# Routing inside the attention, and two sorted sets in place of one set and a dense batch

## The chip, the cores and the metric

One core of a Trainium2 chip runs the whole program. The metric is the device time of one execution in microseconds (us), the median over the runs shown; smaller is better. PE is the matmul engine, DVE the vector engine, ACT the scalar engine, POOL GpSimd, SP the engine that issues most DMAs.

## What is computed

Two pre-norm layers on x of 4 batches, 1024 tokens, 128 channels. Layer 0: causal attention with 16 heads of 8 channels, then a 128 x 128 circulant map (the Fourier layer) with a bias. Layer 1: causal attention with small shared head weights, then a mixture of 8 experts of which each token uses 2. The end, cut from the reference:

```
x = x + _L0_attn_ref(_layernorm(x), W_qkv, W_out)
x = x + _L0_ffn_ref(_layernorm(x), w_freq_real, w_freq_imag, bias)
x = x + _L1_attn_ref(_layernorm(x), Wq, Wk, Wv, Wu, bu)
x = x + _L1_ffn_ref(_layernorm(x), wg1, bg1, wg2, w_in, w_out)
...
g = gelu(xt @ wg1 + bg1); logits = g @ wg2
top_vals, top_idx = jax.lax.top_k(softmax(logits), 2)
h = gelu(einsum('nd,edh->enh', xt, w_in)); o = einsum('enh,ehd->end', h, w_out)
y = einsum('ne,end->nd', gates, o)
```

## The kernel before, in words

All of x stays in SBUF as 32 tiles of 128 tokens (8 per batch). **Attention** is 32 groups: 2 layers x 4 batches x 4 groups of 4 heads. For a group, PE computes scores twice. First query rows by key columns, from which DVE takes row maxima (`block_max`, L1312); POOL makes the shift (L1188), which PE transposes (L639), DVE copies (L1373) and SP sends into the rows of `q_rows` by DMA (L549). Then 36 "units" of shifted scores by keys (L662), which ACT exponentiates out of three PSUM banks (L970), POOL masks on the diagonal (L1208) and PE multiplies with the values (L685). The last copy of a group's outputs is L1003.

Every engine runs its own instruction stream, and the order is written out by hand: `LINES` (L128) is a table of strings, one letter per step. `u` is a unit, `r` a score, `v` a product with values, `H` a shift, `O` an output transpose, `c` a copy, `w` the load of rows of a later group, and `x` the next step of a list made by `steps_between` (L196): normalising, projecting, splitting into bfloat16 parts, mixing (output projection) of the batches between the groups. All five engines walk `ORDER` and take the steps that concern them, so a letter's place sets what each engine does behind what. Behind the loop over `ORDER` each engine has a last part for the experts.

**The experts.** Batches 0 and 3 are dense: for each of 8 experts PE makes the hidden layer of all tokens (L821), ACT its Gelu (L1073), PE the output (L830), and DVE adds it times the gate (`combine`, L1510). Batches 1 and 2 are sorted as one set of 16 tiles. After the attention DVE picks two experts per token, PE counts ranks (`ranks`, L842 to L845), DVE turns these into slots (`route`), POOL writes each token's row to its two slots of a DRAM buffer with 32 indirect DMAs (L1271), and SP loads the buffer back (L557) once all have landed. The buffer has 10 chunks of 4 tiles, each tile for one expert. Per chunk: PE transposes (`sorted_turn`, L857), DVE copies (L1571), PE makes the hidden layer with the weights in `tile_in` (L871), ACT Gelu (L1132), PE the output with `tile_out` (L884), DVE copies it out (L1576), SP stores it to DRAM (L569). POOL copies the hidden weights of a tile's expert to `tile_in` (L1281 reads the expert's number into a register, L1282 copies), ACT those of the output (L1117). At last POOL gathers each token's two outputs with 32 indirect DMAs (L1288) and DVE adds them (`join`, L1588), between the combines of batch 3. Batch 3's own normalising and gate lie among the dense experts of batch 0.

At the load of rows for group 4, SP also clears the whole DRAM buffer (L539, L540) and loads the expert weights (L541, L542).

Of the kernel before, what the change touches and what calls it, by code (L numbers as in the profile page):

```python
# [5 lines left out]
FP32 = mybir.dt.float32  # L6
# [41 lines left out]
FIRST_SORTED, SORTED = 1, 2  # L48
PICKS = 2
SORT_T = SORTED * TT  # L50
CHUNK = 4
CHUNKS = (SORT_T * PICKS + E - 1 + CHUNK - 1) // CHUNK
SLOT_TILES = CHUNKS * CHUNK
LOADS = CHUNKS // 2
C_BEFORE, C_ONES, C_IOTA, C_ALL = C_END + np.cumsum([0, P, P, SLOT_TILES])

BACK = ((0, 3), (3, 6), (6, 9), (9, 12), (12, 15), (15, 16))
DENSE = (0, B - 1)
# [50 lines left out]
def masks_before(n, pb):  # L109
# [31 lines left out]
    "uvruruuvuruuvruuruvcxruuvOuruuvvruuuvcruruuvruruuvuruurvuuHuvruruuvuruuwr",  # L141
    "uuvruuvruruuvcruuurvuOuruuvvruuuvcruruuvruruuvruuxxuuuvuHuruvuuuvruruwv",
    "uuruvrxuuvcruuuruOuuruvrxuruuvvuruuvcxrxruuvruuuvruruxxuvruruuvuruuruuHuvruwrvvr",
    "uuuvcruuruxxuuuvuuOuurxuvuvururuuvcurxuuvruruuvxuruxruvururuuvruuxruvHuwvrrvxxr",
    "uuvcruxOxuruxxruuvruruuxruurvxuvuruxxruruvcuxxxxruruvxurxuruuvxuruxruuvHuuxruruvuruuvruwr",
    "uuvuvruruuvcruuurvuOuruuvvruuuvcruruuvruruuvruuxxuuuvuHuruvuxuuvruruuw",
    "uruuuruurvuvxruuruvcruuOuuxrvuruxruuvruvuruvcruxxruuvruruuvuruuvHuurruvuruuwvr",
    "uuuvruvruuruvcruuuOuruvuruurvuvruuuvcruruuvruruuvruuxxuuuvuuHruvuuuwvrrvvx",
    "uuruvcuruuruOuuruvrurxuuvurvuruuxvcrxruuvruuxxruvruruuvruuxruruvuHuuxrurxuvuruw",
    "uvruvuruuruvcruuxOxuruuvruurxxuruvuvruurxxruuvcruxxxxxruuruvurxuuvHuuvxruruxuvruruuvuwr",  # L150
    "uxruruuvuruvruuuvcruuruvOuruuvvruuuvcruruuvruuxxuuuvuHuruvuuuvruruuvuwr",
    "uuvruvxuruuvcruuruOuuruvrxuruuvvuruuvcxrxruuvruuuvruruuvruuxruvHxuuurruuuruwvr",
    "uuruvvuruuvcruruuvOuruuvvruuuvcruruuvruuruvuruuruvuruuxxuuuvuuHruvuuwrvvrxvc",
    "uuruOuururuuuvrxuruuvuruvrxuurxvcruuuvruruxxuvruruuvururuuvuruxHuurruvuruwxr",
    "uuvruvxuruuruvcruuxrxuruvuruxrxuuvruvuruxxruruuvcruxrurxuvxxuHuuvruruuvuruuvrxuruuv",
# [1539 lines left out]
```

## Time and profile before

| | us |
|---|---|
| median of 3 runs | 1140.07 (1139.12 to 1143.2) |
| the profiled execution | 1141.76 |
| its span, first to last instruction | 1140.0 |
| PE busy in the span | 1047.8 |
| DVE busy | 878.4 |
| ACT busy | 761.4 |
| POOL busy | 508.8 |
| last attention output copied, until | 939.06 |
| first turn of a sorted chunk | 1030.59 |

The attention runs until about 939 us; what follows is the experts. A busy PE is not a PE at its peak, and a mean share hides that the two parts have different limits, so the rows are read by stretch.

### The profile page before, as it was taken

How to read it: one execution, taken by the hardware profiler on the slowest of the kernel's cores; microseconds unless marked ns; L12 is line 12 of the kernel's file. 1: busy time of each engine (PE TensorE's matmuls, PEld its weight loads, DVE VectorE, ACT ScalarE, POOL GpSimd, SP SyncE). 2: the span in 40 equal slices, each digit the busy share in tenths (PEclk: the TensorE clock that was granted, in tenths of full speed). 3: DMA queues.
4: the chain of work that ended last, by engine and by line, in shares of the span. 5: the costliest groups of instructions: out<-in, count | busy, mean ns of one | idle time of the engine just before them, and what ended most of it. 6: DMA issues, size and time to landing. Idle time of an engine off the chain costs nothing.

```text
span 1140.0 us, 26306 instructions
## 1 busy us (share of the span) xinstructions
PE 1047.8 (92%) x9641; PEld 506.4 (44%) x9641; DVE 878.4 (77%) x1353; ACT 761.4 (67%) x1413; POOL 508.8 (45%) x858
## 2 busy tenths in 40 slices
PE   4689599999999999999999999999999988988996
PEld 2334133433344343443344343444334426668875
DVE  7788679988898888888998989998989706433244
ACT  3138468877778878787877878787887773234521
POOL 3416242225365326562635644644523563373273
PEclk9669889999999999999999999999999999898999
DMA  4412721111111211121111211121111000015222
GB/s 118 134 59 58 223 72 40 37 30 30 30 30 58 58 30 30 30 91 32 46 34 30 86 29 30 30 57 57 30 35 26 2 1 1 24 52 140 65 52 79
DMA packets 49172, 59.64 MB, mean 52 GB/s; under 512 B 10467, under 2 KB 28131, under 8 KB 48995
## 3 DMA queue, kind: packets, MB, share of 16 engines
q1 hardware_dynamic: 46130, 53.03, 16.2%
q0 software_dynamic: 2048, 4.20, 1.3%
q8 instruction: 76, 1.25, 0.5%
q10 hardware_dynamic: 864, 0.74, 0.4%
q14 instruction: 54, 0.43, 0.1%
HBM read 38.01 MB, written 22.02 MB: 53 GB/s over the span
## 4 chain that ended last, share of the span: by engine, by line
PE 70%; DVE 9%; ACT 6%; issue 5%; DMA 3%; POOL 3%; SPq 2%; ACTq 1%; POOLq 0%; DVEq 0%
PE psum L685 22%; PE psum L662 14%; PE psum L630 10%; DVE block_max L1312 4%; PE psum L627 4%; ACT probs L970 4%; PE psum L821 3%; PE psum L648 3%; PE psum L705 3%; PE psum L716 2%; PE psum L830 2%; PE psum L695 2%; POOL x_sorted L1271 2%; PE psum L884 2%; PE psum L871 2%
## 5 line engine op out<-in xcount | busy, mean ns | idle before, releaser
L970 ACT ACTIVATE probs<-psum 128x512 f32<-128x512 f32 x1152 | 615.0, 603 | 200.1 <-PE psum L662 198.6
L1312 DVE TENSOR_REDUCE block_max<-psum 128x8 f32<-128x1024 f32 x576 | 673.7, 1218 | 79.6 <-PE psum L630 75.2
L662 PE MATMUL psum<-q_rows,k_rows 50*128 50x512 bf16 (+3 forms) x1536 | 326.3, 329 | 22.0 <-DMA q_rows<-shift_t 13.9
L685 PE MATMUL psum<-probs,vg 128*32 128x512 f32 (+3 forms) x3072 | 326.4, 502 | 6.1 <-ACT out_t L1003 3.8
L630 PE MATMUL psum<-k_rows,q_rows 48*128 48x128 bf16 (+2 forms) x2560 | 266.3, 266 | 11.8 <-DVE block_max L1312 8.6
L1208 POOL TENSOR_SCALAR_AFFINE_SELECT probs<-probs 128x512 f32<-128x512 f32 (+1 forms) x320 | 172.7, 545 | 225.2 <-ACT probs L970 216.4
L662 PEld LDWEIGHTS psum<-q_rows,k_rows 50*128 50x128 bf16 x1536 | 105.1, 94 | 188.0 <-ACT probs L970 134.7
L630 PEld LDWEIGHTS psum<-k_rows,q_rows 48*128 48x128 bf16 x2560 | 119.1, 95 | 148.0 <-DVE block_max L1312 55.0
L685 PEld LDWEIGHTS psum<-probs,vg 128*32 128x32 f32 x3072 | 63.4, 108 | 109.4 <-issue 76.5
L1188 POOL CAST shift<-low 128x32 bf16<-128x32 f32 x32 | 6.7, 209 | 235.9 <-DVE low L1321 235.9
L1073 ACT ACTIVATE probs<-psum 128x1024 f32<-128x1024 f32 x32 | 32.7, 1024 | 75.2 <-PE psum L821 75.2
L627 PE MATMUL psum<-mask 64*128 64x512 bf16 (+1 forms) x512 | 76.6, 335 | 1.1 <-DVE block_max L1312 1.0
L1510 DVE SCALAR_TENSOR_TENSOR x<-psum,probs,x 128x128 f32<-128x128 f32 x128 | 34.5, 343 | 54.3 <-PE psum L830 54.3
L1226 POOL TENSOR_SCALAR xn<-x,mv,rstd 128x128 f32<-128x128 f32 x88 | 68.9, 800 | 0.1
L830 PEld LDWEIGHTS psum<-w_out,probs 128*128 128x128 f32 x512 | 59.4, 192 | 6.7 <-issue 6.0
L821 PE MATMUL psum<-v,w_in 128*128 128x512 f32 x128 | 59.3, 608 | 2.3 <-DVE x L1327 1.5
L830 PE MATMUL psum<-w_out,probs 128*128 128x128 f32 x512 | 59.4, 275 | 0.0
L1271 POOL DMA_INDIRECT x_sorted<-qk,block_max x32 | 31.6, 987 | 43.6 <-DVE block_max L1548 34.2
L1384 DVE RECIPROCAL rden<-psum 128x32 f32<-128x32 f32 x32 | 11.4, 358 | 42.3 <-PE psum L648 41.6
L1288 POOL DMA_INDIRECT q_rows<-y_sorted,block_max x32 | 32.0, 1001 | 24.9 <-DMA y_sorted<-xn 15.5
L1003 ACT ACTIVATE out_t<-psum 128x512 f32<-128x512 f32 x64 | 39.2, 612 | 3.4 <-PE psum L685 3.4
L705 PE MATMUL psum<-xn_t,w 128*128 128x512 f32 x64 | 37.1, 680 | 3.5 <-ACT xn_t L970 3.1
(159 smaller groups left out, 864.4 us busy)
## 6 DMA issues: line engine op xcount, KB each, us to landing
k_rows<-k_split SPq DMA_DIRECT2D x378, 32.0 KB
q_rows<-q_split SPq DMA_DIRECT2D x63, 96.0 KB
q_split<-parts SPq DMA_DIRECT2D x21, 256.0 KB
k_split<-parts SPq DMA_DIRECT2D x21, 256.0 KB
q_rows<-q_split SPq DMA_DIRECT2D x63, 64.0 KB
q_rows<-x_sorted SPq DMA_DIRECT2D x4, 512.0 KB, 6.6
out<-x SPq DMA_DIRECT2D x4, 512.0 KB, 4.0
q_rows<-q_split SPq DMA_DIRECT2D x63, 32.0 KB
```

The source lines that it names most:

```text
L627: nc.tensor.matmul(blocks[:, :, upper], m.mask[tile, j, :], m.mask[tile, 2 + j, upper].unsqueeze(1).broadcast_to([ROW_TILE, 4, P - ROW_TIL ...
L630: done = nc.tensor.matmul(m.psum[:, bank, col:col + w], m.q_rows[rows_of(e, False), buf, pair, i * P:(i + 1) * P], m.k_rows[rows_of(e, Fal ...
L662: done = nc.tensor.matmul(m.psum[:, bank, col:col + w], m.k_rows[rows_of(e, True), buf, pair, kb * P:(kb + 1) * P], m.q_rows[rows_of(e, Tr ...
L685: done = nc.tensor.matmul(m.psum[32 * hh:32 * hh + 32, OUT_BANK, q0 % BANK:q0 % BANK + w], m.vg[:, n % 2, kb, hh, :], m.probs[:, (n * len( ...
L705: done = nc.tensor.matmul(m.psum[:, bank, :], weight, m.xn_t[:, half * BANK:(half + 1) * BANK], start=True, stop=True)
L821: done = nc.tensor.matmul(m.psum[:, 2 * j + half, :], m.w_in[:, e, j * P:(j + 1) * P], m.xn_t_all[:, DENSE[k], half * BANK:(half + 1) * BA ...
L830: done = nc.tensor.matmul(m.psum[:, bank + t // 4, (t % 4) * P:(t % 4 + 1) * P], m.hidden[:, 2 * (e % 2) + j, t * P:(t + 1) * P], m.w_out[ ...
L970: nc.scalar.activation(out, m.psum[rows, UNIT_AT[number % UNIT_DEPTH], 0:columns], function, **more).then_inc(bank_read, 1)
L1208: nc.gpsimd.affine_select(out=tiles, in_=tiles, compare_op=ALU.is_ge, fill=0.0, base=0, pattern=pattern, channel_multiplier=-1).then_inc(m ...
L1226: done = nc.gpsimd.tensor_scalar(m.xn[:, t, :], m.x[:, n, :], m.mv[:, n, 0:1], m.rstd[:, n:n + 1], ALU.subtract, ALU.mult)
L1271: nc.gpsimd.indirect_dma_start(m.x_sorted, bass.IndirectOffsetOnAxis(ap=m.index[:, k, t:t + 1], axis=0), m.rows[:, t, :], None, bounds_che ...
L1312: nc.vector.tensor_reduce(out, blocks, axis=AX.X, op=ALU.max).then_inc(ring_read, 1)
```

## The change

- The sorted batches are 0, 1 and 2, in two sets: batches 0 and 1 (16 tiles, 10 chunks) and batch 2 (8 tiles, 6 chunks). Only batch 3 stays dense. So 16 chunks in place of 10, and 8 dense expert steps in place of 16.
- Gate, logits, picking of experts, rank count and slots of both sets are steps of `ORDER` (`routing`), letters `x` inside the attention: for the first set behind the mixing of batch 1 (group 25, counting from 0), for the second behind that of batch 2 (group 30). To make room the preparation of layer 1 moves earlier in the table, in groups 12 to 21. Picking uses two maxima and no pairwise comparison; the rank count has bfloat16 operands.
- The 16 rows of the first set are normalised (`normed`) and scattered (`scatter`, two indirect DMAs each) by POOL as steps of `ORDER` too; all 16 stand ahead of the third batch's mixing, in groups 26.7 to 29.3. The second set is scattered by POOL after the attention.
- SP loads the first set's chunks during the last groups. It also loads the hidden weights of each tile from DRAM into one of three `tile_in` buffers (`load_in`: a register read and a DMA per tile) where POOL copied them from SBUF.
- Batch 3's statistics, turn, gate and logits lie among the chunks (`LATE_AT`, and behind `move_out` of chunks 0 to 2 on DVE).
- The clearing of the DRAM buffers moves from group 4 to groups 9, 10, 13 and 14 (`CLEARED_AT`), in halves.
- POOL's gathers and DVE's joins cover 24 tiles in nine pieces (`BACK`, `JOIN_AFTER`).

```diff
-FIRST_SORTED, SORTED = 1, 2
+SETS = ((0, 2), (2, 1))
+SET_CHUNKS = [(PICKS * n + E - 1 + CHUNK - 1) // CHUNK for n in SET_TILES]
+FIRST_SCATTERS = 16
+OUT_BUFFERS = 4
+IN_BUFFERS = 3
-DENSE = (0, B - 1)
+JOIN_AFTER = ((0, 1), (2,), (3,), (4,), (5, 6), (7,), (8,), ())
+LATE_AT = {4: 0, 5: 1, 6: 2, 7: 3}
...
-    "uvruruuvuruuvruuruvcxruuvOuruuvvruuuvcruruuvruruuvuruurvuuHuvruruuvuruuwr",
+    "uvruruuvuruuvruuruvcxruuvOuruuvvruuuvcruruuvruruuvuruurvuuHuvruruuvuruuwxx",
...
-    "uvvuuuvcuuuvOxuuuuuuuuuuvuvxuuvcuuuvxuvuuxvuuvuuxuuvuuuuxxvvvcOxxxxxxxxx",
+    "uuvuvuuvcuuuvOuuuvvuuuvcuuuvuuuuvuuuuvuuuuvuuuuvuuuvvvcOxxx",
...
+def routing(k):
+    return [("gate", k), ("logits", k), ("pick", k, 0), ("pick", k, 1), ("pick", k, 2), ("gexp", k), ("pick", k, 3), ("ranks", k),
+            ("route", k, 0), ("route", k, 1), ("route", k, 2), ("route", k, 3)]
...
-    for b in range(B - 1):
-        steps += mixing(1, b)
-    last = mixing(1, B - 1)[:-2]
-    steps += [("gate", 0), ("gate", 1)] + last[:2] + [("logits", 0), ("logits", 1)] + last[2:]
-    return steps
+    steps += mixing(1, 0) + mixing(1, 1) + routing(0) + [("normed", 0, n) for n in range(SET_TILES[0] // 4)]
+    scatters, third = [("scatter", 0, t) for t in range(SET_TILES[0])], mixing(1, 2)
+    steps += scatters[:FIRST_SCATTERS] + third[:3] + scatters[FIRST_SCATTERS:] + third[3:] + routing(1)
+    return steps + mixing(1, B - 1)[:3]
...
-                        sp.dma_start(m.x_sorted[0:B * T, :], every).then_inc(m.cleared, 16)
+                        if n in CLEARED_AT[k]:
...
-            sp.wait_ge(m.scattered, 16 * SORT_T * PICKS)
+            def load_in(c):
+                k = CHUNK_SET[c]
+                sp.wait_ge(m.tiles_known, k + 1)
+                for t in range(CHUNK):
+                    at = CHUNK_IN_SET[c] * CHUNK + t
+                    e = sp.value_load(m.sets[k].tile_expert[:, at:at + 1], min_val=0, max_val=E - 1)
+                    sp.dma_start(m.tile_in[c % IN_BUFFERS][:, t, :],
...
             for c in range(CHUNKS):
+                if c + IN_BUFFERS < CHUNKS:
+                    sp.wait_ge(m.sorted_made, c + 1)
+                    load_in(c + IN_BUFFERS)
+                if c > 0:
+                    store_sorted(sp, m, c - 1)
+                if c == LOAD_SECOND:
+                    sp.wait_ge(m.scattered[1], 16 * PICKS * SET_TILES[1])
...
+                    for n in range(SET_CHUNKS[0] // 2, LOADS):
+                        load_sorted(n)
...
-                pe.wait_ge(m.tile_in_made, CHUNK * (c + 1))
+                pe.wait_ge(m.tile_in_loaded[c % IN_BUFFERS], 16 * CHUNK * (c // IN_BUFFERS + 1))
...
+            def scatter(k, t):
+                r = m.sets[k]
+                for pick in range(PICKS):
+                    at = pick * r.n + t
+                    nc.gpsimd.indirect_dma_start(r.x_sorted, bass.IndirectOffsetOnAxis(ap=r.index[:, at:at + 1], axis=0), r.rows[:, t, :], None,
+                                                 bounds_check=r.tiles_all * P - 1, oob_is_err=False).then_inc(m.scattered[k], 16)
...
+            second = m.sets[1]
+            pool.wait_ge(values_done, past(NB * GROUPS_ALL))
+            pool.wait_ge(rstd_ready, past(at_norm(3, SETS[1][0]) + 1))
+            norm_rows(second, range(second.n))
```

**Where instructions move.** POOL, before: behind the last mask of the attention stand the normalising of the sorted rows (L1264), the 32 indirect DMAs (L1271) and then the copies of weights.

```order
L1208 AFFINE_SELECT probs<-probs 128x2x256 x2
L1208 AFFINE_SELECT probs<-probs 128x4x128
L1264 TENSOR_SCALAR qk<-x,mv,rstd 128x128 x16
L1271 DMA x_sorted<-qk,block_max 5120x128 x32
L1281 TENSOR_LOAD block_max
L1281 ISA x2
L1282 ISA
L1282 COPY out_t<-w_in 128x256
```

POOL, with the change, in groups 26 to 28: masks are L1293 now, the rows L1252, the scatters L1259, the shift L1273 and L1275, the value copy L1247.

```order
L1252 TENSOR_SCALAR qk<-x,mv,rstd 128x128 x8
L1259 DMA x_sorted<-qk,parts 5120x128 x2
L1293 AFFINE_SELECT probs<-probs 128x2x128 x2
L1273 CAST shift<-low 128x2x16
L1275 TENSOR_TENSOR shift<-low,shift 128x2x16
L1293 AFFINE_SELECT probs<-probs 128x2x256 x2
L1293 AFFINE_SELECT probs<-probs 128x4x128
L1247 COPY vg<-v 128x32x8
L1259 DMA x_sorted<-qk,parts 5120x128 x2
L1293 AFFINE_SELECT probs<-probs 128x2x128 x2
L1293 AFFINE_SELECT probs<-probs 128x2x256
L1259 DMA x_sorted<-qk,parts 5120x128 x2
```

The scatters stand between masks in pairs, and twice eight stand together ahead of a shift. Nothing of them is left behind the attention but the 16 of the second set.

ACT, before, at the end of the attention: one switch to Gelu for the gates of three batches, then the rest of the attention needs no exponentials (the next switches belong to the experts).

```order
L970 ACTIVATE probs<-psum 128x512 x6
L970 ACT_TABLE_LOAD
L970 ACTIVATE gate_g<-psum,bg 128x512
L970 ACTIVATE gate_g<-psum,bg 64x512
L1003 ACTIVATE out_t<-psum 128x512
L970 ACTIVATE raw<-psum 128x512 x2
L975 ACTIVATE logits<-psum 128x4x4x8
```

ACT, with the change, at the routing of the first set in group 25 (L1044 is L970 of before, L1146 and L1147 are the gates' exponentials):

```order
L1044 ACT_TABLE_LOAD
L1044 ACTIVATE gate_g<-psum,bg 128x512
L1044 ACT_TABLE_LOAD
L1044 ACTIVATE probs<-psum 128x512 x2
L1049 ACTIVATE logits<-psum 128x4x4x8
L1044 ACTIVATE probs<-psum 128x512 x9
L1146 ACTIVATE parts<-parts 128x128
L1147 ACTIVATE parts<-parts 128x16
L1044 ACTIVATE probs<-psum 128x512 x5
L1044 ACTIVATE parts<-psum 128x136
```

There is a switch to Gelu and one back, and again at the second set.

SP, before, behind the last shift of the attention: five loads of sorted rows, then stores.

```order
L549 DMA q_rows<-shift_t 2x16x128 x4
L557 DMA q_rows<-x_sorted 128x8x128 x4
L557 DMA k_rows<-x_sorted 128x8x128
L560 DMA out<-x 128x8x128
L569 DMA y_sorted<-k_rows 128x4x128 x4
```

SP, with the change, for one chunk: L622 reads the expert's number and sets registers, L623 loads that expert's hidden weights, L495 stores an earlier chunk.

```order
L495 DMA y_sorted<-probs 128x4x128
L622 TENSOR_LOAD parts
L622 ISA x2
L623 ISA
L623 DMA out_t<-in_L_ffn_w_in 128x256
L622 TENSOR_LOAD parts
L622 ISA x2
L623 ISA
L623 DMA out_t<-in_L_ffn_w_in 128x256
```

A chunk has four such loads and one store on SP, where it had the store alone.

## Rows read from the trace of the kernel before

**Rows 1.** The shift's copy on DVE, once per group: duration ns min/median/max, first and last start.
```profile
L1373 DVE COPY shift_t<-psum x32: 203/208/217, 66.8 to 904.4; 64x128 bf16<-64x128 bf16 x32
```

**Rows 2.** Busy time by window: PE, PEld, DVE, ACT, POOL (instructions), granted clock, DMA share, GB/s.
```profile
500.00:600.00 100.00, 97.71 (x1012) 41.09 (x1012) 90.81 (x122) 78.96 (x152) 44.31 (x93) 1.00 0.18 49
```

**Rows 3.** Chain of waits, 940 to 1035: start us, us, what.
```profile
972.65 6.43 PE psum L845 x30
...
1023.46 2.26 DMA x_sorted<-qk,block_max
...
1030.59 1.94 PE psum L857 x8
```

**Rows 4.** Chain of waits, one sorted chunk.
```profile
1042.64 0.44 PE psum L857 x4
1043.07 1.79 PE psum L884 x16
1044.86 1.79 PE psum L871 x16
```

**Rows 5.** Timeline, end of attention: start us, us, engine, line, what [idle before].
```profile
938.48 0.58 ACT L1003 ACTIVATE out_t<-psum 128x512 f32<-128x512 f32 x1
...
941.87 1.08 ACT L970 ACTIVATE raw<-psum 128x512 f32<-128x512 f32 x2 [2.81 <-PE psum L695]
942.05 1.97 PE L731 MATMUL psum<-wg,gate_g 128*128 128x32 f32 x16
...
943.95 3.59 PE L716 MATMUL psum<-w,raw 128*128 128x128 f32 x16
```

**Rows 6.** Timeline, batch 3's turn and gate on PE, and a chunk's copy on DVE.
```profile
987.38 1.04 PE L910 MATMUL psum<-const,xn 128*128 128x128 f32 x8
...
995.36 1.05 PE L723 MATMUL psum<-v,wg 128*32 128x512 f32 x4
...
1043.11 0.69 DVE L1571 COPY k_rows<-psum 128x512 f32<-128x512 f32 x1 [1.53 <-PE psum L857]
```

**Rows 7.** Chain of waits, its last piece on DVE.
```profile
1134.13 0.35 DVE x L1588
```

**Rows 8.** Source line of POOL's register reads: duration ns min/median/max.
```profile
L1281 POOLq TENSOR_LOAD <-block_max x40: 282/285/611, 1009.2 to 1065.0; - x40
```

**Rows 9.** Timeline of POOL's weight copies that follow these reads.
```profile
1044.35 0.40 POOL L1282 COPY out_t<-w_in 128x256 f32 x1 [0.27 <-issue]
...
1045.01 0.40 POOL L1282 COPY out_t<-w_in 128x256 f32 x1 [0.27 <-issue]
```

**Rows 10.** Source line of SP's stores of chunks, issue time ns.
```profile
L569 SPq DMA_DIRECT2D y_sorted<-k_rows x4: 359/360/360, 1041.6 to 1053.6; - x4
```

**Rows 11.** Timeline of SP, loads of sorted rows.
```profile
1025.80 4.57 SPq L557 DMA_DIRECT2D q_rows<-x_sorted  x4
```

**Rows 12.** Waits between 115 and 170: us in total, times, longest.
```profile
PE psum L662 <- DMA q_rows<-shift_t: 12.1, 1, 12.1
```

**Rows 13.** DMA issues: KB each, median us to landing.
```profile
x_sorted<-in_L_attn_x SPq DMA_DIRECT2D x1, 512.0 KB, 9.6
```

**Rows 14.** Timeline, table switch on ACT, and a routing step on DVE.
```profile
936.03 1.28 ACT L970 ACT_TABLE_LOAD   x1
...
937.33 1.26 ACT L970 ACTIVATE gate_g<-psum,bg 128x512 f32<-128x512 f32 x2
...
981.29 0.29 DVE L1546 TENSOR_REDUCE probs<-probs 128x16 f32<-128x128 f32 x1
```

**Rows 15.** Groups of the page: busy us, mean ns, idle before and releaser.
```profile
L1208 POOL TENSOR_SCALAR_AFFINE_SELECT probs<-probs 128x512 f32<-128x512 f32 (+1 forms) x320 | 172.7, 545 | 225.2 <-ACT probs L970 216.4
...
L1271 POOL DMA_INDIRECT x_sorted<-qk,block_max x32 | 31.6, 987 | 43.6 <-DVE block_max L1548 34.2
```

**Rows 16.** Busy time by window (columns as in rows 2), while scatters ran.
```profile
990.00:1000.00 10.00, 10.00 (x51) 6.17 (x50) 2.16 (x8) 3.75 (x4) 7.59 (x8) 1.00 0.17 55
```

**Rows 17.** Timeline, POOL's normalising of the sorted rows.
```profile
936.81 12.43 POOL L1264 TENSOR_SCALAR qk<-x,mv,rstd 128x128 f32<-128x128 f32 x16
```

More of the change, by code:

```diff
@@ new lines, in __init__ @@
+        q, k = ([words(rows, g) for g in range(GROUPS)] for rows in (self.q_rows, self.k_rows))
+        self.sorted = [q[0], k[0], q[1], k[1], q[2], q[3], k[3], q[0]]
+        self.back = [x.rearrange("p (t k d) -> p t k d", k=PICKS, d=D) for x in (k[0], q[1], k[1], q[2], q[3], k[3])]
+        self.sorted_t = k[2].rearrange("p (n c) -> p n c", n=2)
+        vg_words = self.vg[:, :, :, :, :].rearrange("p n t h c -> p (n t h c)")
+        self.sorted_out = [x[:, n * BANK:(n + 1) * BANK] for x in (self.probs[:, 3, :], self.att[:, 0].rearrange("p t d -> p (t d)"))
+                           for n in (0, 1)]
@@ L375, in __init__ @@
+        self.sets = [first, Routing(nc, 1, part_words, first.end, vg_words[:, 0:T].rearrange("p (t d) -> p t d", d=D))]
+        assert self.sets[1].end <= PARTS * T
+        late = self.dft[:, :, :].rearrange("p a b -> p (a b)")
+        self.late_const = late[:, 0:int(C_ALL - C_END)]
+        self.earlier, self.ones = late[:, 0:P // 2].bitcast(BF16), late[:, P // 2:P].bitcast(BF16)
+        self.descending = late[:, P:P + E]
+        self.tile_number = late[0:1, P + E:int(C_ALL - C_END)]
         self.psum = ctx.enter_context(nc.psum_tensor("psum", [P, 8, BANK], FP32))
@@ new lines, in deviations, with normalise @@
+            def deviations(item):
+                dve.wait_ge(seed_made, past(at_norm(*item[1:]) + 1))
+                reciprocal_deviations(nc.vector, dve, item)
+            def normalise(item, reader):
+                s, b, half = item[1:]
+                dve.wait_ge(rstd_ready, past(at_norm(s, b) + 1))
+                if half == 0 and reader:
+                    dve.wait_ge(bank_filled, past(UNIT_AT_ORDER[reader] + 1))
+                for t in range(4 * half, 4 * half + 4):
+                    n = b * TT + t
+                    done = nc.vector.tensor_scalar(m.xn[:, t, :], m.x[:, n, :], m.mv[:, n, 0:1], m.rstd[:, n:n + 1],
+                                                   ALU.subtract, ALU.mult)
+                done.then_inc(normalised, 1)
@@ L1617, in _ @@
                 move_out(c)
+                if c == 0:
+                    statistics(("stats", 3, LATE))
+                elif c == 1:
+                    deviations(("rstd", 3, LATE))
+                elif c == 2:
+                    for half in (0, 1):
+                        normalise(("norm", 3, LATE, half), last_before(len(ORDER), ("turn",)))
+                elif c == max(LATE_AT) + 2:
+                    dve.wait_ge(late_read, past(4))
+                    move_logits(LATE, B, 0)
+            pick_gates(LATE, B, 0, 1)
+            dve.wait_ge(gates_made, past(1))
+            for r in m.sets:
+                dve.wait_ge(r.step, 25)
             for e in range(E):
                 if e > 0:
-                    dve.wait_ge(mixed, past(E + e))
-                combine(1, e)
-                if e > 1:
-                    join(e - 2)
+                    dve.wait_ge(mixed, past(e))
+                combine(e)
+                for n in JOIN_AFTER[e]:
+                    join(n)
 def preln_two_layers(nc, dram, out):
```

697 lines of the change are left out of this document (374 added, 323 removed).

## Prediction

> **What bounds the kernel now.** I read the page first, then the chain of waits in order of time, then the timeline of single stretches. An attention group takes 27.0 us: 32 shifts lie between 66.8 and 904.4, so (904.4 - 66.8) / 31 [rows 1]. In a stretch of 100 us of it PE is busy for 97.7, DVE for 90.8 and ACT for 79.0 [rows 2]: the attention is bound by PE, and DVE is close behind. In the chain of waits the reader should see that what follows is not bound that way. Before the first sorted chunk is turned at 1030.59, the chain goes through a rank count (30 matmuls), the scatters on POOL and the landing of the last one, 2.26 us [rows 3]. The dense work of batch 0 fills part of that time. From then on PE is bound again: a chunk is 0.44 + 1.79 + 1.79 = 4.02 us of matmuls without a gap [rows 4], and the dense batch 3 comes after the chunks.
>
> **The change, part by part.** All terms are against the profiled execution: 1141.76 us, span 1140.0.
>
> *The wait for the sorting, -84.1.* The last copy of attention outputs ends at 939.06, ACT's copies of the turned batch 3 end at 942.95, logits hold PE from 942.05, and the last mixing runs from 943.95 to 947.54 [rows 5]. With the logits moved into the attention the mixing can follow the two copies, a microsecond earlier, and ends at about 946.5. In the changed kernel the turns of chunk 0 stand right behind it on PE; its rows were scattered more than two groups earlier and are loaded while the last groups run. So the first turn moves from 1030.59 to 946.5: -84.1. Rank count, scatters and batch 0's eight dense experts all lie inside this stretch, so none is counted again.
>
> *Six more chunks, +24.1.* Ten chunks become sixteen: 6 x 4.02 [rows 4].
>
> *The late steps of batch 3, +3.1.* Its turn, gate and logits now stand between chunk matmuls on PE: 1.04 + 1.05 [rows 6] and half of the 1.97 for sixteen logits matmuls [rows 5].
>
> *Its statistics on DVE, +1.5 (0 to 3).* A chunk costs DVE two copies of 0.69 [rows 6], so 2.6 us of 4.02 are free. Statistics, deviations and normalising of batch 3, some 3 us each, come behind chunks 0, 1 and 2, so a turn's copy comes up to 0.5 us late three times.
>
> *The end, -0.6.* Behind the last combine there is still a join [rows 7]; with the change the joins are over before that combine, which takes 0.35 and the step before it off the end.
>
> *Expert weights by SP, +4 (0 to 20).* Copies from SBUF by POOL become DMAs issued by SP, four per chunk, each behind a register read. No row shows such a pair. On POOL the read is 0.285 us [rows 8], and the copies start 0.66 apart though they take 0.40 [rows 9], so its sequencer takes 0.66 for the read, the register steps and the issue. On SP a store of 256 KB issues in 0.36 [rows 10]. That makes 4 x (0.66 + 0.36) + 0.41 for the store = 4.5 us per chunk where PE needs 4.02. The loads run three chunks ahead: from the end of one hidden step to the start of the third after it are 10.3 us; less 4.1 to issue and 2.3 to land, 3.9 us of lead are left. Thirteen chunks at 0.5 late are 6.5; the three loads of the second set's rows hold SP for some 4.5 (four took 4.57 [rows 11], the later ones longest); late steps and DVE give back 4.6; over the lead remain 2.5. I take 4, as an address from a register may cost more than a fixed one. The other end is in the rivals.
>
> *The stall at 132 us, -6.5 (0 to -9.6).* PE waits 12.1 us for shift rows [rows 12], which queue on SP behind the clearing of the sorted buffer (2.6 MB, landing 9.6 us after its issue [rows 13]) and 2.1 MB of expert weights. The clears move to groups 9, 10, 13 and 14; the weights stay. By bytes these alone need 7 to 9 us from issue, which leaves a wait of 5 to 6. The moved clears stand behind row loads on SP, and the next shift comes more than half a group later, which covers them; without that cover each would cost its own landing.
>
> *Routing inside the attention, +8 (0 to +30).* PE gains six gate matmuls (1.6 by [rows 6]), logits (1.97, of which a microsecond is in the first term) and rank counts of 17 and 9 matmuls, at most 5.6 by the 6.43 us for 30 of [rows 3], which took two passes each; I take 3. Together 6. DVE gains 27 small operations per set at 0.2 to 0.3 us [rows 14], about 7 us inside half a group where its free share is some 9%; PE then waits with full score banks, and I take 2.5 per set, 5. ACT switches to Gelu and back twice inside the attention where it switched once: three loads more at 1.28 [rows 14], 3.8. Against that stands the last group: it takes 34.1 us (904.4 to 938.5) where 27.0 is the mean, since mixing, normalising, turns and gate of batch 2 lie in it; these move ahead, and I take 7 off. 6 + 5 + 3.8 - 7 = 8.
>
> On the table switch the row shows that the gate's Gelu starts at 937.33, right where the load of 1.28 ends [rows 14]. The Trainium skill (ScalarE: Activation LUTs, "What ACT_TABLE_LOAD costs") puts a drain of about 1.38 us on top of each switch; by that the three switches would cost some 4 us more, an estimate from that page, and the sum would end near 1094.
>
> *Scatter in the attention, 0 of its own.* An indirect DMA holds POOL for 0.99 + 0.30 us [rows 15], and 32 take 41 us. They stand in 2.6 groups, 70 us. Masks (10 a group at 0.545 [rows 15]), a value copy and the shift take 6.3 a group, so 54 us are free. The runs of eight (10.3 us) stand where POOL has no mask to make before the next group's shift. That gap is their cover; without it, see the second rival.
>
> Sum: -84.1 + 24.1 + 3.1 + 1.5 - 0.6 + 4 - 6.5 + 8 = **-50.5 us**. The profiled execution lies 1.7 above the median of the runs shown, 1140.07; taken from the median this gives 1089.5.
>
> **Rivals.**
>
> *SP paces the chunks.* If a weight load takes SP 1.35 us, not 1.02, a chunk takes 5.8 and the lead is 2.6: 13 x 1.8 + 4.5 - 4.6 - 2.6 = 20, 16 more than my term: 1105.5. For it: SP has issued nothing from a register in this trace. Against: three buffers, and a cheap store.
>
> *Scatters hold the masks.* Each pair blocks POOL for 2.6 us. If PE sees half of the 16 pairs in full, it is +20: 1109.5. For it: values wait for masks, and PE has no slack. Against: normalising and splitting of batches stand between masks today, and PE is busy for 97.7% all the same.
>
> *The scatter is slow beside attention and eats the gain.* It was measured while DVE was busy for 2.16 us in 10 [rows 16]; in the attention DVE is busy for 9 in 10. At a price p per indirect DMA the excess over POOL's free time is 32p - 54. From p = 3.5 us that is 58, and the kernel is slower than before by 0.5% or more, with masks late behind runs of eight; at p = 3.1 it ends near 1135. Against: DVE reads PSUM in attention, and the mean of the 32, of which some ran beside DVE's combine, is 0.99 [rows 15]. The Trainium skill (SBUF — State Buffer, "SBUF: two separate sides") speaks for it: descriptors of a DMA from the POOL queue pass a port that DVE can hold, and one of 0.62 us took 3.1 beside a DVE copy. No row here shows that.
>
> *The second set is late.* POOL can start its rows after 939 and needs 8 x 0.78 [rows 17] + 16 x 1.29 + 2.3, so they are there at 968, and SP asks at about 976. Ten late would end at 1092 to 1099.
>
> *It comes out better.* No cost in the attention, none on SP, the stall nearly gone: 1073 or less.
>
> **How the numbers follow.** The forecast has 0.66, SP's pace 0.12, held masks 0.08, a late second set 0.04, the better case 0.07, the slow scatter 0.03. The range reaches from 1072 (all open terms at their good ends) to 1108, which takes in SP's pace and the late set and about half of the held masks; most of the better case, the rest of the masks and the slow scatter are outside, under 0.2. About 0.5% (5.7 us) can be told from no change. Faster by more: all cases but the last and a little else, 0.95; within: 0.02; slower: 0.03.
>
> **What would show it.** Right: the first turn of chunk 0 right behind the last mixing; chunks 4.0 to 4.5 us apart; the wait at 132 us down to about 5; the last attention output copied between 932 and 950. Wrong: PE waiting for tile_in in most chunks (SP); values waiting for POOL's masks between 740 and 860 (held masks); indirect DMAs of over 2 us; a last attention output after 960; PE waiting for the sixth load of sorted rows (second set).

## The result and the profile after

The changed kernel takes 1111.56 us (median of 4 runs, 1108.7 to 1113.83) where the kernel before took 1139.95 (1140.07 above; a fourth run is in): a ratio of 0.9745, 95% interval 0.9711 to 0.9778. The forecast was 1089.5, its range 1072 to 1108. The direction held; the gain is 28 us instead of 50, and the time lies above the range. The profiled execution took 1113.83 (span 1112.1), 22.6 over the 1091.3 that the sum gives for a profiled execution. Two marks split this: the first turn of sorted rows, forecast at 948.0 (1030.59 - 84.1 - 6.5 + 8), comes at 966.06, 18.1 late; what follows it takes 146.0 where 109.4 + 32.1 = 141.5 was forecast, 4.5 more.

The page of the changed kernel: span and busy time of the engines.

```profile
span 1112.1 us, 26510 instructions
PE 1021.4 (92%) x9529; PEld 485.6 (44%) x9529; DVE 870.3 (78%) x1341; ACT 763.2 (69%) x1434; POOL 529.4 (48%) x858
```

The attention first. Busy time by window of the kernel before: groups 0 to 2, 3 to 23, 24 to 30, and from the last shift to the last copy of attention outputs. A group is counted from POOL's first instruction for its shift (L1188, and L1273 in the changed kernel). The columns are those of [rows 2].

```profile
64.72:164.96 100.24, 83.40 (x743) 33.81 (x745) 75.17 (x113) 62.18 (x117) 40.76 (x51) 0.87 0.30 90
164.96:717.89 552.93, 540.43 (x5523) 224.74 (x5516) 495.05 (x595) 439.78 (x843) 247.84 (x458) 1.00 0.15 42
717.89:903.35 185.46, 180.80 (x1855) 76.21 (x1854) 167.55 (x211) 148.01 (x283) 85.23 (x166) 1.00 0.13 36
903.35:939.06 35.71, 31.91 (x247) 11.36 (x239) 4.95 (x22) 28.81 (x55) 20.37 (x43) 0.95 0.01 1
```

The same four windows of the changed kernel:

```profile
65.65:156.56 90.91, 82.69 (x743) 33.67 (x745) 75.18 (x113) 62.15 (x117) 40.73 (x51) 0.91 0.26 70
156.56:726.81 570.25, 554.40 (x5579) 234.99 (x5573) 502.18 (x634) 443.36 (x849) 280.12 (x512) 1.00 0.18 51
726.81:920.92 194.11, 182.00 (x1860) 75.14 (x1856) 171.04 (x220) 150.90 (x287) 105.77 (x183) 0.98 0.14 37
920.92:960.07 39.15, 32.41 (x220) 8.89 (x220) 7.26 (x31) 27.20 (x56) 9.52 (x19) 0.78 0.31 82
```

Length less PE's busy time is PE's idle time. It was 16.8, 12.5, 4.7 and 3.8 us; it is 8.2, 15.9, 12.1 and 6.7. The stall at 132 us (window one) gave back 8.6 and the other windows lost 13.7. The new order puts some shifts earlier or later among the exponentials, so behind window one it is the sums that can be compared, less the single windows. PE's busy time rose by 15.0 in sum. The share of the clock that is missing, times the length of its window (1 - 0.87 over 100.24, and so on), gives 14.8 us before and 20.7 after, so about 6 of the 15.0 are, by this estimate, the same matmuls at 1.2 instead of 2.4 GHz. What is new on PE is little: 16 rows of logits (the row below), 26 of rank counts, which keep it busy for 2.0 us at most, and no gate, since 12 rows of gates stand in both attentions (L723 and L811).

```profile
L819 PE MATMUL psum<-wg,gate_g 128*128 128x32 f32 (+1 forms) x16 | 2.1, 270 | 0.0
```

That makes about 4 us, and some 5 of the 15.0 are told by nothing here. The attention is 20.1 us longer (894.4 for 874.3), and it ends at 960.07 where 939.06 + 1.5 was forecast.

What PE waited for more in it shows in the waits of both traces (us in total, times, longest). First before, then with the change; L750 is L662 of before, L773 is L685:

```profile
PE psum L662 <- ACT probs L970: 4.6, 14, 0.5
PE psum L685 <- POOL probs L1208: 1.6, 7, 0.5
```

```profile
PE psum L750 <- ACT probs L1044: 10.2, 31, 0.5
PE psum L773 <- POOL probs L1293: 6.5, 15, 1.3
```

Exponentials cost PE 5.6 us more and masks 4.9 more; waits for row maxima rose by some 4.

Then the chunks. The chain of waits of the changed kernel from the last mixing (L804) on; L959 is a chunk's turn, L973 its hidden step, L986 its output step, L622 and L623 are SP's register read and its weight load.

```profile
964.01 2.05 PE psum L804 x16
966.06 0.87 PE psum L959 x8
966.94 1.09 issue
968.02 3.81 PE psum L973 x32
...
975.86 0.33 SPq L622
976.23 0.15 SPq L622
976.64 0.34 SPq L623
977.02 0.37 SPq L622
...
980.46 0.44 SPq L495
981.02 0.37 SPq L622
...
1007.31 0.43 SPq L495
1007.86 4.78 DMA q_rows<-x_sorted
1012.68 0.66 PE psum L959 x4
```

From 975.86 to 1007.86 the chain does not leave SP: reads, loads and a store per chunk, the stores at 980.46 and 1007.31 five chunks apart, 5.4 us each, where PE's matmuls take 4.02 [rows 4]. Because SP is late, it also issues the sixth load of sorted rows late, at 1007.86. PE, which still has matmuls of earlier chunks, waits 1.3 us for its landing at 1012.64 and then 2.6 for the weights that SP issues behind it. In all PE waits for weights so often ahead of a hidden step (the view names no releaser for them and calls it issue):

```profile
PE psum L973 <- issue: 9.6, 9, 2.6
```

### The profile page after: what moved, and what is told of

The parts are those of the page before. It is cut to its first block, busy times and chain, and to the rows that moved or that the text cites. A ratio compares the mean times of both kernels' runs of the same rounds, so it can differ in the third digit from the quotient of the medians.

```text
span 1112.1 us, 26510 instructions
## 1 busy us (share of the span) xinstructions
PE 1021.4 (92%) x9529; PEld 485.6 (44%) x9529; DVE 870.3 (78%) x1341; ACT 763.2 (69%) x1434; POOL 529.4 (48%) x858
## 4 chain that ended last, share of the span: by engine, by line
PE 72%; DVE 8%; ACT 7%; issue 5%; DMA 3%; SPq 3%; POOL 2%; ACTq 1%; DVEq 0%; POOLq 0%
PE psum L773 23%; PE psum L750 14%; PE psum L718 10%; ACT probs L1044 5%; DVE block_max L1403 5%; PE psum L715 4%; PE psum L736 3%; PE psum L793 3%; PE psum L938 3%; PE psum L929 2%; PE psum L804 2%; PE psum L783 2%; PE psum L973 2%; PE psum L986 1%; DMA q_rows<-shift_t 1%
## 5 line engine op out<-in xcount | busy, mean ns | idle before, releaser
L1044 ACT ACTIVATE probs<-psum 128x512 f32<-128x512 f32 x1152 | 611.8, 605 | 187.9 <-PE psum L750 186.3
L750 PE MATMUL psum<-q_rows,k_rows 50*128 50x512 bf16 (+3 forms) x1536 | 325.3, 332 | 18.9 <-ACT probs L1044 10.2
L773 PE MATMUL psum<-probs,vg 128*32 128x512 f32 (+3 forms) x3072 | 329.8, 508 | 12.0 <-POOL probs L1293 6.5
L1293 POOL TENSOR_SCALAR_AFFINE_SELECT probs<-probs 128x512 f32<-128x512 f32 (+1 forms) x320 | 172.7, 548 | 226.3 <-ACT probs L1044 223.2
L750 PEld LDWEIGHTS psum<-q_rows,k_rows 50*128 50x128 bf16 x1536 | 104.9, 95 | 192.1 <-ACT probs L1044 147.2
L773 PEld LDWEIGHTS psum<-probs,vg 128*32 128x32 f32 x3072 | 63.7, 109 | 116.2 <-issue 76.7
L1273 POOL CAST shift<-low 128x32 bf16<-128x32 f32 x32 | 6.7, 209 | 187.6 <-DVE low L1412 187.6
L1378 POOL DMA_INDIRECT k_rows<-y_sorted,parts x24 | 24.2, 1007 | 55.1 <-DMA y_sorted<-probs 48.1
L1169 ACT ACTIVATE probs<-w_out 128x256 f32 x64 | 26.4, 416 | 32.0 <-issue 16.7
L1155 ACT ACTIVATE probs<-psum 128x1024 f32<-128x1024 f32 x16 | 16.4, 1023 | 34.3 <-PE psum L929 34.3
L736 PEld LDWEIGHTS psum<-const,out_t 128*128 128x128 f32 x256 | 27.5, 141 | 21.9 <-issue 18.9
L736 PE MATMUL psum<-const,out_t 128*128 128x128 f32 x256 | 34.7, 279 | 2.4 <-DVE block_max L1403 1.5
L715 PEld LDWEIGHTS psum<-mask 64*128 64x128 bf16 x512 | 22.4, 95 | 33.0 <-DVE block_max L1403 17.5
L1259 POOL DMA_INDIRECT x_sorted<-qk,parts x32 | 31.7, 990 | 9.4 <-issue 7.5
```

The source lines that it names most:

```text
L715: nc.tensor.matmul(blocks[:, :, upper], m.mask[tile, j, :], m.mask[tile, 2 + j, upper].unsqueeze(1).broadcast_to([ROW_TILE, 4, P - ROW_TIL ...
L736: done = nc.tensor.transpose(m.psum[:, bank + t // 4, t % 4 * P:(t % 4 + 1) * P], m.out_t[:, n % 2, t * P:(t + 1) * P], ident)
L750: done = nc.tensor.matmul(m.psum[:, bank, col:col + w], m.k_rows[rows_of(e, True), buf, pair, kb * P:(kb + 1) * P], m.q_rows[rows_of(e, Tr ...
L773: done = nc.tensor.matmul(m.psum[32 * hh:32 * hh + 32, OUT_BANK, q0 % BANK:q0 % BANK + w], m.vg[:, n % 2, kb, hh, :], m.probs[:, (n * len( ...
L1044: nc.scalar.activation(out, m.psum[rows, UNIT_AT[number % UNIT_DEPTH], 0:columns], function, **more).then_inc(bank_read, 1)
L1293: nc.gpsimd.affine_select(out=tiles, in_=tiles, compare_op=ALU.is_ge, fill=0.0, base=0, pattern=pattern, channel_multiplier=-1).then_inc(m ...
```

## Experiments

**All four expert numbers in one read** (one_read below). One register load for a chunk's four numbers, without a range check, in place of four.

```
-                for t in range(CHUNK):
-                    e = sp.value_load(... [:, at:at + 1], min_val=0, max_val=E - 1)
+                _, experts = nc.values_load_multi_w_load_instructions(... [:, first:first + CHUNK],
+                    engines=[mybir.EngineType.SP], min_val=0, max_val=E - 1, ...)
+                for t, e in enumerate(experts):
                     sp.dma_start(...)
```

> SP reads the four expert numbers of a chunk at once (one register load, no range check) instead of four times; its DMAs are the same. Theory 'SP paces the chunks' (a load takes it 1.1 us in the changed kernel, a chunk 5.3 to 5.7 where PE needs 4.0): from the first turn to the first matmul of the dense batch 72 to 75 us instead of 87.3, kernel 1097 to 1100 instead of 1111.6. Rival 'landing of weights or PE's own waits pace them': 84 us or more, kernel above 1108. The hole of 8 us at the sixth load of sorted rows should go with it, since SP reaches that load some 14 us sooner.

Measured: 1098.19 us (1097.63 to 1100.36), ratio 0.9642 [0.959, 0.9694], 13.4 under the changed kernel. From the first turn (964.06) to the end of the span are 132.1 us instead of 146.0; to the dense batch's second hidden step, the mark of the expectation, 73.6 instead of 87.3. Its chain of waits in the chunks (L961 the turn, L988 output, L975 hidden):

```profile
1005.61 0.44 PE psum L961 x4
1006.04 1.79 PE psum L988 x16
1007.83 1.79 PE psum L975 x16
1009.62 0.44 PE psum L961 x4
```

This is the pitch of before, 4.01 us, with no SP in it. The source line of the reads shows why: 64 reads of 0.27, each with a register step and a check behind it, became 16 of 0.39 (name, count, ns min/median/max, first and last start). First the changed kernel:

```profile
L622 SPq TENSOR_LOAD <-parts x64: 263/269/557, 939.5 to 1040.4; - x64
L622 SPq FUSED_REGOPS  x64: 152/152/194, 940.0 to 1040.7; - x64
```

Then this one:

```profile
L621 SPq TENSOR_LOAD <-parts x16: 294/388/667, 938.7 to 1017.7; - x16
```

SP paced the chunks, and by its late sixth load made the hole behind them. Of PE's nine waits for weights one is left, the 1.1 us ahead of the first hidden step. The run takes reads and checks away together and does not tell which weighs more.

**The second set's loads earlier, alone.**

```
-LOAD_SECOND = 6
+LOAD_SECOND = 4
```

> The loads of the second set's rows are issued at chunk 4 instead of 6; nothing else. Theory 'SP paces the chunks': SP has the same work in all and only the order changes, so the hole of 8 us at chunk 10 closes, but what SP caught up in it is lost again: 0 to 4 us faster. Rival 'the late second set costs by itself': 6 to 9 us faster, 1103 to 1105.

Measured: 1115.57 (1107.45 to 1121.03), ratio 0.9805 [0.9741, 0.987]: no gain. In its profile the dense batch starts 81.0 us behind the first turn (959.7 to 1040.7), in the changed kernel 81.2 (965.9 to 1047.1). PE no longer waits for rows, but the hole is not gone, it has moved: SP issues the three loads at 990.34 to 992.75 and the weights behind them late, and PE waits 4.4 us ahead of the hidden step at 1001.29.

```profile
PE psum L973 <- issue: 11.3, 9, 4.4
```

So nothing is won, as the theory of SP's pace has it, though that theory expected the hole to close. The run tells something else: its attention stands in the same order as the changed kernel's, yet takes 889.9 us, not 894.4, in this profile, which is of its fastest run. Windows of the changed kernel around its last shift:

```profile
900.00:920.00 20.00, 19.39 (x214) 8.38 (x207) 18.57 (x18) 16.53 (x29) 11.87 (x28) 1.00 0.01 1
920.00:940.00 20.00, 17.64 (x112) 5.24 (x115) 7.76 (x33) 12.72 (x29) 5.63 (x12) 0.66 0.51 134
```

and of this kernel:

```profile
900.00:920.00 20.00, 18.55 (x199) 8.58 (x196) 17.61 (x20) 16.52 (x30) 10.74 (x22) 1.00 0.01 2
920.00:940.00 20.00, 17.20 (x146) 5.56 (x147) 7.20 (x30) 17.31 (x37) 5.84 (x11) 1.00 0.61 159
```

In the same place PE did 112 matmuls at a granted clock of 0.66 and 146 at 1.00. One order of instructions is run with and without this fall.

**No other activation table in the attention.** The two gates take Identity for Gelu, so their values change.

```
-                    evacuate(item, m.gate_g[rows, item[1], :], ACT.Gelu, ...)
+                    evacuate(item, m.gate_g[rows, item[1], :], ACT.Identity, ...)
```

> The two gates inside the attention use Identity instead of Gelu (their numbers are no longer the reference's), so ACT loads no other table before the attention ends. Theory 'table switches stop ACT, PE waits behind it and the clock falls': three loads of 1.28 us, the waits behind them and half of the 13.7 us at 1.2 GHz after 922: 6 to 10 us faster, and the last attention output is copied at 950 to 955 instead of 960. Rival 'the loads are hidden in the two score banks': 0 to 2 us. In between (3.8, the loads alone) means that the clock falls for another reason.

Measured: 1110.43 (1110.01 to 1110.83), ratio 0.9744 [0.9692, 0.9795], no difference. PE's idle time in the attention is 42.8 of 892.3 us where the changed kernel has 42.9 of 894.4:

```profile
65.00:957.30 892.30, 849.52 (x8396) 353.04 (x8394) 755.67 (x996) 678.70 (x1302) 435.97 (x763) 0.98 0.18 51
```

The loads were hidden, as the rival had it; the term of 3.8 us was nothing.

**A quarter of the scatters.** Four of the first set's sixteen tiles are scattered, the others keep the cleared rows.

```
-                    scatter(0, item[2])
+                    if item[2] % 4 == 0:
+                        scatter(0, item[2])
```

> Of the sixteen tiles of the first set four are scattered and twelve left out (their slots keep the cleared rows, so the output is another). Theory 'scatters hardly cost in attention': groups 27 to 29 get 0 to 3 us shorter in sum. Rival 'scatters hold the masks': PE waits for masks 6.5 us in the changed kernel's attention, 1.6 before, and with the clock that falls behind it 6 to 10 us go.

Measured: 1107.96 (1103.36 to 1110.46), ratio 0.973 [0.9674, 0.9786]. Its profiled run is the fastest of its four. The attention takes 886.4 us in it, with 42.5 of idle: 24 indirect DMAs less left PE's waits as they were, and what is shorter is PE's busy time, 843.88 for 851.50, with the same number of matmuls, at 0.99 of the clock:

```profile
64.10:950.50 886.40, 843.88 (x8396) 351.32 (x8394) 755.48 (x996) 683.26 (x1306) 412.98 (x739) 0.99 0.18 50
```

PE's wait for masks is 6.1 us here, 6.5 in the changed kernel. Scatters do not hold PE, and the growth of that wait from the 1.6 of before has another cause.

**Less of POOL's new work** (this and the following on top of the first experiment). POOL normalises and scatters four tiles of the set; the rest is left out.

```
-                    norm_rows(r, range(4 * item[2], 4 * item[2] + 4))
+                    if item[2] == 0:
+                        norm_rows(r, range(0, 4))
...
-                    scatter(0, item[2])
+                    if item[2] < 4:
+                        scatter(0, item[2])
```

> On top of one_read, POOL normalises and scatters four of the first set's sixteen tiles (the others keep the cleared rows, so the output is another): 9.4 us of normalising and 31 us of scatter less, in groups 26 to 29. Theory 'POOL's new work is hidden': the attention gets 0 to 2 us shorter. Rival 'normalising before the masks holds them': 4 to 6 us shorter, since PE waits 2.6 us for masks there and DVE's banks fill behind it.

Measured: 1094.06 (1092.88 to 1095.52), ratio 0.9581 [0.9538, 0.9624], 4.1 under one_read, and the attention 4.7 shorter, inside what the rival expected. But not by its mechanism: PE's idle time in the attention is 43.4 us, in one_read 42.8, and the wait for masks 6.4 for 6.5. What is shorter is busy time, 844.4 for 849.7 for the same matmuls, so again the clock: 0.968 to 0.973 in its runs, 0.962 to 0.967 in the nine runs of one_read and its repeat. Why less work on POOL should go with a better clock stays open.

**Rank matmuls three times.**

```
+                for again in range(3):
                     nc.tensor.matmul(... m.earlier, r.picked, start=True, stop=False)
                     ...
```

> On top of one_read, the rank matmuls of both sets run three times in a row into the same bank (the last time counts). That is 2 x 26 matmuls more on PE inside the attention, about 10 us at the 5.3 us that the one time takes. Theory 'PE bounds the attention, its added work is paid in full': PE busy in the attention 9 to 11 us more and the attention 8 to 11 us longer than in one_read. Rival 'PE has slack behind DVE in these groups': 0 to 4 us longer, idle time of PE falls by the difference.

Measured: 1101.61 (1097.03 to 1103.28), ratio 0.9633 [0.9584, 0.9682]. The attention is 4.9 us longer and PE busy 5.1 more, but the group with the first set's ranks grew by only 1.2 (33.1 to 34.3) for 34 matmuls more, and group 28, where no rank stands, by 2.8, at a lower clock. So the expectation was wrong in its price: 198 ns is the duration of one, but they overlap, and 66 of them keep PE busy for 3.0 us:

```profile
L838 PE MATMUL psum<-parts,dft 128*128 128x64 bf16 (+14 forms) x66 | 3.0, 198 | 0.0
```

**Twice DVE's work in the routing.** Ahead of 27 of the 28 operations of a set (the prediction counted 27) a reduction that nobody reads.

```
+            def idle():
+                nc.vector.tensor_reduce(m.spare[:, m.spared:m.spared + 1], m.const[:, 0:256], axis=AX.X, op=ALU.max)
```

> On top of one_read, each of the 27 small DVE operations of a set's routing is preceded by a reduction of 128 x 256 whose result nobody reads: some 0.35 us each, 9 to 10 us more per set, about as much as the routing itself or somewhat more. Theory 'DVE's small operations make PE wait at about a third of their own time' (2.5 us for 7 in the prediction): attention 6 to 8 us longer. Rival 'DVE is full there, each of its microseconds is paid': 15 us or more. Rival 'hidden': under 3 us.

Measured: 1110.92 (1108.91 to 1114.19), ratio 0.9726 [0.9678, 0.9774], 12.7 over one_read. Its attention is 14.8 us longer, between the 6 to 8 of the theory and the 15 of the rival. The group with the first set's routing, and the last group with the second's, in one_read:

```profile
782.09:815.15 33.06, 30.56 (x318) 12.75 (x316) 30.29 (x51) 27.18 (x55) 22.06 (x34) 1.00 0.19 54
...
920.08:958.07 37.99, 31.27 (x220) 8.50 (x220) 7.26 (x31) 27.20 (x56) 9.52 (x19) 0.82 0.31 85
```

and here:

```profile
780.50:826.56 46.06, 37.28 (x318) 14.46 (x316) 39.67 (x78) 27.75 (x55) 21.78 (x33) 0.81 0.15 39
...
931.47:971.80 40.33, 31.59 (x220) 8.48 (x220) 16.64 (x58) 27.46 (x56) 9.49 (x19) 0.79 0.30 79
```

Both groups got 9.4 us of DVE. In the first PE's idle time went from 2.5 to 8.8, and then the same 318 matmuls took 37.28 us instead of 30.56, since the clock fell to 0.81: 13.0 in sum, half of it waiting and half the clock behind it. In the last group, where DVE has little else to do, it cost 2.3. The waits alone (6.3 + 2.0 for 18.8) are 0.44 of DVE's time, near the 0.36 of the prediction; the clock doubled the price where it fell. In the first group the new waits are for row maxima (5.1 and 2.5 us), as the prediction had it, in the last one for the picks that the rank count needs (2.5).

**The routing spread out.** Steps of POOL's normalising between the parts of the first set's routing; its last two parts among the scatters.

```
-routing(0) + [("normed", 0, n) ...]
+[gate, logits, p0, p1, n0, p2, gexp, p3, n1, ranks, r0, n2, n3, r1]
+scatters[10:10], scatters[5:5] = [r3], [r2]
```

> On top of one_read, the routing of the first set keeps its operations, but they no longer stand in two clumps: normalising steps of POOL stand between its parts, and the last two parts (experts of the tiles, gates) stand among the scatters, two groups later. Theory 'a DVE that is busy for 9 in 10 pays a clump of 9 us in full, but hides the same operations where they lie apart': the group with the routing (33.1 us) becomes 2 to 4 us shorter, the groups behind it at most 1 longer, the kernel 1 to 4 us faster than one_read. Rival 'the sum counts, not the clump': attention the same within 1 us.

Measured: 1106.65 (1105.8 to 1107.89), ratio 0.9693 [0.9676, 0.971], and 1098.05 (1096.73 to 1100.28), ratio 0.9613 [0.9596, 0.963], for the repeat of one_read beside it:

> The same kernel as one_read, on the same chip as spread_routing, so that the two can be told apart: 1097 to 1100 us, the group with the routing 33.1 us.

8.6 us slower, a miss: the group took 41.2 us, not 30. The group, and waits of PE in it (us in total, times, longest):

```profile
781.35:822.53 41.18, 35.04 (x318) 13.63 (x316) 30.12 (x45) 27.66 (x55) 25.49 (x38) 0.88 0.21 49
```

```profile
PE psum L778 <- POOL probs L1298: 3.0, 2, 2.8
PE psum L837 <- DVE parts L1536: 1.6, 1, 1.6
```

The normalising that was moved forward stands ahead of masks on POOL, and the rank matmuls, which PE meets in its own order, now come before DVE has picked. One wait of 2.8 us and one of 1.6, and behind them PE was busy for 35.04 us with the 318 matmuls that take 30.56 at full clock. It tests the order of POOL more than that of DVE.

**Only the last two parts later.** The same without moving POOL's steps; in the table two letters `x` move to the next two lines.

> On top of one_read, the last two parts of the first set's routing (six DVE operations, 2.0 us: the experts of the tiles and the gates, which nobody needs before 940) stand among the scatters, one and two groups later; nothing else moves. Theory 'DVE is full in the group of the routing and empty enough behind it': that group 1.5 to 2.5 us shorter (33.1 to about 31), groups 28 and 29 at most 0.5 longer in sum. Rival 'the clump is not what PE waits for': the group the same within 0.5. On the whole kernel 1 to 2 us, less than its runs can tell; the group's time decides.

```
+    scatters[10:10], scatters[5:5] = [r3], [r2]
```

Measured: 1100.21 (1098.8 to 1103.66), ratio 0.9658 [0.9633, 0.9682]; the group 32.6 for 33.1. The rival has it: 2.0 us of DVE taken out gave 0.4, a rate of 0.2 where putting in cost 0.44 in waits. One group in one profile of each is little to rest a rule on.

**The clears back at group 4.** All four halves are issued there.

```
-CLEARED_AT = ((9, 10), (13, 14))
+CLEARED_AT = ((4, 4), (4, 4))
```

> On top of one_read, the four clears of the sorted buffers stand again behind the row loads of group 4, ahead of its shift, as in the kernel before; nothing else. Theory 'the clears were the larger part of the stall at 132 us': the wait for shift rows in group 2 goes from 3.5 us back to about 12, and the attention is 7 to 9 us longer. Rival 'the expert weights alone make it': under 3 us.

Measured: 1109.89 (1108.96 to 1118.79), ratio 0.974 [0.968, 0.98], 11.7 over one_read, and the attention 12.0 longer, more than the 7 to 9 expected. The wait for shift rows is 14.6 us, 3.5 in the changed kernel and 12.1 before [rows 12]; the buffers of two sets are also larger than before's one. First the changed kernel's row, then this one's:

```profile
PE psum L750 <- DMA q_rows<-shift_t: 3.8, 2, 3.5
```

```profile
PE psum L752 <- DMA q_rows<-shift_t: 14.9, 2, 14.6
```

**The expert weights later too.** At the row loads of groups 17 and 21; who uses them waits at the end of the attention.

```
-                        sp.dma_start(m.w_in[:, :, :], ...).then_inc(m.late_loaded, 16)
-                        sp.dma_start(m.w_out[:, :, :, :], ...).then_inc(m.late_loaded, 16)
+                    if n == WEIGHTS_AT[0]:
+                        sp.dma_start(m.w_in[:, :, :], ...).then_inc(m.weights_loaded, 16)
+                    if n == WEIGHTS_AT[1]:
+                        sp.dma_start(m.w_out[:, :, :, :], ...).then_inc(m.weights_loaded, 16)
```

> On top of one_read, the two loads of all expert weights (2.1 MB, ahead of the shift rows of group 4 in SP's queue) stand behind the row loads of groups 17 and 21. Theory 'they are what is left of the stall': the wait for shift rows of 3.5 us in group 2 goes, group 2 becomes 3 to 4 us shorter, and if the clock then no longer falls at 135 another 3: 1092 to 1095. Rival 'they only cost elsewhere': group 2 shorter, groups 14 to 20 longer by as much, 1097 to 1100.

Measured: 1092.53 us (1091.33 to 1096.98), ratio 0.9595 [0.957, 0.962], 5.7 under one_read and the fastest kernel of the study. The wait is gone, and group 2 takes 25.5 us instead of 32.3: 3.5 of this is the wait, the rest the clock, which no longer falls behind it.

## Why the prediction was wrong, step by step

*The wait for the sorting (-84.1): right in kind.* The first turn stands right behind the last mixing (964.01 and 966.06 in the chain), and comes 6.0 us behind the last copy; 7.4 was assumed.

*Expert weights by SP (+4): a term that was mis-sized, measured 13.9.* The step that failed is "4 x (0.66 + 0.36) + 0.41 = 4.5 us": a load takes SP 1.1 us and at times more (read, register steps, check, issue), not 1.02, and with the store a chunk takes 5.4. More than that, the lead of three chunks was counted as cover; but the loads of chunks 1 and 2 go into buffers that the end of the attention still holds, and they fill SP from 961 to 971, while the first hidden steps already run. There was no lead to use up. The first rival, "SP paces the chunks", had the mechanism and a price of 16 more; it happened, with 9.9 more. The fourth, the late second set, shows in the sixth load, for which PE waits 1.3 us, but is a part of the same: issued earlier, it wins nothing.

*Six chunks, late steps, statistics and end (24.1 + 3.1 + 1.5 - 0.6 = 28.1): 22.7 without SP's part.* (132.1 less 109.4.) The chunks of one_read come 4.01 apart as forecast. What is less are the ends: the first two chunks' turns and hidden steps take 8.0 us (964.06 to 972.05), 10.3 before (1030.59 to 1040.85), and from the dense batch's second hidden step to the end 58.8 us pass, 61.5 before. The latter is all behind the start of the last output step, 13.2 us for 15.9, so the end gave 2.7 and not 0.6.

*The stall (-6.5): -8.6, by the idle time of the window and by the wait itself.* The clears were the larger part of the cause, as one run shows by putting them back; what was left of the wait went when another run moved the weights.

*Routing inside the attention (+8): the step that failed most.* Outside the stall the attention has 13.7 us more of idle time and 15.0 more of busy time, some 29 in place of 8. Its four parts:
- PE +6: about 4 by the rows. The six gate matmuls were no gain, they stood in the attention before.
- DVE +5: about 4 at most, by which PE's waits for row maxima grew in the whole attention. The group of the first set's routing is idle for 2.5 us in all, and in the last group the list of PE's waits names no DVE. The rate of 0.44 holds for work that is added on top.
- ACT's tables +3.8: nothing. The rule on a drain of 1.38 us in the Trainium skill (ScalarE: Activation LUTs, "What ACT_TABLE_LOAD costs") would have made this larger, and no idle time of PE shows either.
- the last group -7: an error of accounting. Work that moves out of a group into others that have no slack is paid there; the sum of PE's busy time over all groups shows no relief. In the last group itself PE's busy time less the missing clock is about 24 us, 30 before, so the work did leave it; yet the group takes 39.15 us, not 35.71. Its shift stands six exponentials earlier in the order (12 of its group are still to come, 6 before), and 7 us more of the clock are missing. And it is left with exponentials and values, in which PE and ACT wait for one another. In the changed kernel, 942 to 953, with the clock at its higher level:

```profile
942.00:953.00 11.00, 8.85 (x60) 2.06 (x52) 0.00 (x0) 9.69 (x21) 0.41 (x1) 1.00 0.14 39
```

From the timeline of ACT in it:

```profile
945.11 2.06 ACT L1044 ACTIVATE probs<-psum 128x512 f32<-128x512 f32 x4 [0.16 <-PE psum L750]
...
947.56 2.07 ACT L1044 ACTIVATE probs<-psum 128x512 f32<-128x512 f32 x4 [0.39 <-PE psum L750]
```

Neither engine is full: four exponentials come every 2.45 us, in which ACT is busy for 2.06.

*What was not in the sum at all: the clock, about 6 us.* Every small wait was priced as its own length. But behind a stretch with waits the granted clock fell, for 14 us behind the last shift alone (0.66 between 920 and 940), and PE's work there took up to twice its time. The four runs of the changed kernel show the size: at a mean clock of 0.962 they took 1113.83 and 1113.42, at 0.967 1109.7 and 1108.7.

*The other rivals.* "Scatters hold the masks" and "the scatter is slow beside attention" did not happen. PE does wait 4.9 us more for masks, but as long with a quarter of the scatters. An indirect DMA took as long with DVE busy for nearly 9 in 10 (171.04 of 194.11) as it did beside the dense batch; the line in the changed kernel (ns min/median/max) against 987 in [rows 15]:

```profile
L1259 POOL DMA_INDIRECT x_sorted<-qk,parts x32: 966/979/1244, 810.2 to 881.0; - x32
```

So the rule that a POOL queue's descriptors wait for a port that DVE holds (the Trainium skill, SBUF — State Buffer, "SBUF: two separate sides") did not show here. The page states it of certain DVE operations only, and most of DVE's time in this attention, 652 us of 756, went into row maxima, which it reads from PSUM; so this is no test of the rule itself.

*Signs and slips.* Two of the signs of being wrong came, the last attention output after 960 and PE waiting for the sixth load; for weights PE waited in half of the chunks. Two sums are off by little: the terms add up to 1089.6, and at their good ends to 1073, where 1089.5 and 1072 stand.

*The balance of the miss.* At the first turn 18.1, in round numbers: the relief that was none 7, the clock 6, busy time of PE that nothing tells 5, other waits of PE 5 (13.7 where 8.8 was forecast), a start of the attention that is 0.9 later, less 2 for new work that was forecast too high, 2 for the stall and 1.4 for a shorter chain behind the last copy. Behind it 4.5: SP +9.9, the rest -5.4. The other waits are by the lists for exponentials, masks and row maxima. Why those for exponentials and masks grew stays open, and so does what sets whether the clock falls at 920: neither the table loads nor the scatters nor POOL's normalising changed PE's idle time by as much as 1 us, and no run undid the packing of layer 1's preparation into groups 12 to 21, which is the rival that is left.

## What to carry to other kernels

Work that is moved out of a stage is not saved by that: book it where it goes, and take relief only where that place has room on the engine that bounds it. A queue that issues DMAs with addresses from registers is an engine with its own busy time: add up its reads, steps and issues per iteration against the pitch of the loop, and read all the registers of an iteration at once if you can. And price a wait of the engine that bounds the kernel at more than its length when the clock falls behind it: 9.4 us more on DVE cost 6.3 of waiting and 6.7 of clock.

## What the runs showed of the hardware

- One register load that fetches four numbers takes 0.39 us at the median, one that fetches a single number 0.27; with the steps that fall away, four loads of 128 KB issue in 1.88 us in most chunks instead of 3.6 to 4.1.
- The clock's falls are not a property of the order alone: the same attention ran with 0.66 and with 1.00 granted between 920 and 940, and the totals of one kernel split by it (quarter_scatter: 1103.36 and 1105.51 at 0.975 and 0.972, 1110.41 and 1110.46 at 0.963).
- A table load on ACT in the middle of an attention in which PE is busy for 94% (182.00 of 194.11) cost nothing that PE's idle time shows.
